# A four-layer graph network on one core: one index copy for four scatters, and transposed rows taken one group later

## The chip, the core and the metric

The kernel runs on one core of a Trainium2 chip. Its engines are TensorE (PE in the profile; its weight loads are PEld), VectorE (DVE), ScalarE (ACT), GpSimd (POOL) and SyncE (SP), which here only issues DMAs and waits. Each engine works through its own list of instructions in order; a wait on a semaphore holds up everything that stands behind it in that list. The metric is the device time of one execution in microseconds (us); less is better.

## What is computed

Four graph layers run one after another on a table `x` of 50,000 nodes with 128 features, along 25,000 edges that are sorted by their destination. Before each layer the rows are normalised and clipped at zero, and the layer's result is added to `x`:

```python
h = relu(layernorm(x)); x = x + relu(segment_sum(msg[edge_type, src], dst) + h @ W_loop + b)   # REL
h = relu(layernorm(x)); x = x + attention(h, src, dst)                                          # ATT
h = relu(layernorm(x)); x = x + sage(sage(h) -> layernorm -> relu) -> layernorm                 # SAGE0, SAGE1
h = relu(layernorm(x)); x = x + segment_sum(norm * (h @ W)[src], dst)                           # GCN
```

A SAGE step is `h @ W_self.T + mean(h[src] over dst) @ W_neigh.T + bias`. So there are five phases: REL, ATT, SAGE0, SAGE1, GCN.

## The kernel before

Every phase has an edge stage and then a node stage. The edge stage works in 49 rounds of four tiles of 128 edges: GpSimd gathers the rows of the edges' sources, the other engines turn them into one sum for each destination. The node stage works in 98 groups of 512 nodes (four rows on each partition): it loads a group, computes and stores it.

**The chased layers** are SAGE0, SAGE1 and GCN. Their edge stage leaves its sums in SBUF (`parked`). Then two things run at once: GpSimd scatters `parked` to the table `sums` in DRAM, 49 rounds of four indirect DMAs (`scatter_parked`), and the node stage runs behind it, group by group. SyncE holds a group's load of `sums` (L690, in `load_s`) until the rounds that reach into this group have landed: it reads the due round from SBUF into a register (L688, a TENSOR_LOAD) and waits for the semaphore that GpSimd counts up in `round_landed` (L830). One round covers the destinations of about two groups.

Each scatter needs its 128 row numbers in a column of `tidx`; GpSimd copies them there from `last_i`, one column for each tile (`copy_index`, L833), one tile ahead of the DMA that reads it (L844).

**The order on each engine in a node stage** is set by `run_steps`: a list of steps, each with a lag. In turn t of the loop a step with lag n works on group t - n, and the steps stand in the order of the list. For ScalarE the list is `stages` in its `node_phase`:

- `in_root`, `out_root`, `mid_root`: small square roots of variances (L1113, L1164, L1147), each waiting for VectorE's moments;
- `take_turned`: copies a group's transposed rows from PSUM to `n_ht` (L1139; L1136 in SAGE1), waiting for TensorE's transposes (L1377);
- `normalise`: four activations that write `n_h` (L1125), waiting in REL and GCN for VectorE's scales (`in_shifts`, L1845), then for the buffer. TensorE's transposes read `n_h`.

TensorE's list is `products`, lag 3 in REL and GCN and lag 2 in SAGE0, then `turn_rows` (the transposes), lag 1 or 0. `products` first waits for `n_ht`; in REL and SAGE0 it starts with a bias matmul (L1394), then come the matmuls L1401 and, outside SAGE0, L1404 that adds the scattered sums.

In REL, VectorE's `add_product` (L1866) takes the product of a group, and writes into one of four output slots; it waits until the store of the group four earlier has left that slot. SyncE's turn is load of x (L665, lag 0), load of sums (L690, lag 2, which waits until `products` four groups earlier has released the slot), store (L711, lag 9). During REL's node stage GpSimd also fetches, for ATT, the rows that are already stored (`fetch_dst`, L910, `park_dst`, L919); ATT's gathers stand behind that in GpSimd's list.

Of the kernel before, what the change touches and what calls it, by code (L numbers as in the profile page):

```python
# [103 lines left out]
def gnn_stack_kernel(nc, x, src, dst, edge_type, w_rel, w_loop, b_loop, w_q, w_k, w_v,  # L104
                     w_self0, w_neigh0, b0, w_self1, w_neigh1, b1, ln_g, ln_b, w_gcn, out):
    fp32 = mybir.dt.float32
    i32 = mybir.dt.int32
# [57 lines left out]
    with ctx:  # L165
        def sb(name, shape, dt=fp32):
            return ctx.enter_context(nc.sbuf_tensor(name, shape, dt))
# [75 lines left out]

        gidx = sb("gidx", [P, GOT, TPR], i32)
        didx = sb("didx", [P, 2, TPR], i32)
        tidx = sb("tidx", [P, 16], i32)
        sidx = sb("sidx", [P, GOT, TPR], i32)
        slot_keys = sb("slot_keys", [P, 2, 3, TPR], bf16)
        got = sb("got", [P, GOT, TPR, W])
# [224 lines left out]
        def parked_before(phase):  # L474

            return CHASED.index(phase) * ROUNDS
# [254 lines left out]
        def _(pool):  # L731
# [34 lines left out]
            for phase in range(5):  # L766
# [62 lines left out]
                    pool.wait_ge(scattered[b].sem, (parity_first(seg_index(phase), b) + r // 2 + 1) * 16 * TPR)  # L829
                    pool.sem_inc(rounds_landed.sem, 1)  # L830

                def copy_index(t):
                    nc.gpsimd.tensor_copy(tidx[:, t % 16:t % 16 + 1], last_i[:, t:t + 1])\  # L833
                        .then_inc(tidx_ready.sem, 1)

                def scatter_parked(r):
                    pool.wait_ge(parked_ready.sem, parked_before(phase) + r + 1)
                    for j in range(TPR):
                        t = r * TPR + j
                        if t + 1 < TILES:  # L840
                            copy_index(t + 1)
                        pool.wait_ge(tidx_ready.sem, CHASED.index(phase) * TILES + t + 1)
                        gate(pool)
                        pool.indirect_dma_start(  # L844
                            out=sums[:, :], out_offset=bass.IndirectOffsetOnAxis(ap=tidx[:, t % 16:t % 16 + 1], axis=0),
                            in_=parked[:, t, :], in_offset=None,
                            bounds_check=bound, oob_is_err=False).then_inc(scattered[r % 2].sem, 16)

# [24 lines left out]
                elif phase == REL:  # L873

                    run_steps(pool, [(gather, 0), (scatter, 5)], ROUNDS, GOT, behind=GOT)
                    pool.wait_ge(s_tails, 1)
                    pool.wait_ge(s_zero_sums, 16 * ZERO_COUNT)
                    for d in range(KEPT_ROUNDS):
                        scatter_held(d)
                        if d > 0:  # L880
                            held_landed(d - 1)
                    held_landed(KEPT_ROUNDS - 1)
                else:

                    run_steps(pool, [(gather, 0)], ROUNDS, GOT, behind=GOT)
                    if phase == SAGE1:
                        pool.wait_ge(turned.sem, turned.credit + (seg_index(phase) + 1) * ROUNDS)
                    else:
                        pool.wait_ge(h_ready.sem, h_ready.credit + normalised_before(phase) + ROUNDS)
                    gate(pool)  # L890
                    copy_index(0)
                    for r in range(ROUNDS):
                        scatter_parked(r)
                        if r > 0:
                            round_landed(r - 1)
                    round_landed(ROUNDS - 1)
# [47 lines left out]
        def _(act):  # L944
# [164 lines left out]
            def node_phase(phase):  # L1109
# [51 lines left out]
                def out_root(g):  # L1161
# [3 lines left out]
                        .then_inc(out_sd_ready.sem, 1)  # L1165

                stages = {
                    REL: [(in_root, 1), (out_root, 6), (take_turned, 2), (normalise, 1)],
                    ATT: [(out_root, 3)],
                    SAGE0: [(mid_root, 5), (take_turned, 1), (normalise, 0)],  # L1170
                    SAGE1: [(mid_root, 4), (take_turned, 1), (mid_normalise, 5)],
                    GCN: [(in_root, 1), (take_turned, 2), (normalise, 1)],
                }[phase]
                run_steps(act, stages, GROUPS, SLOTS)

# [823 lines left out]
```

## Time and profile before

| what | value |
|---|---|
| three runs | 3589.23, 3594.93 and 3595.39 us, median 3594.93 us |
| span of the profiled execution | 3593.4 us |
| busy share of the span | PE 68%, DVE 69%, ACT 48%, POOL 73% |
| REL, node stage | about 535 to 903 us of the span |
| SAGE0, scatters and node stage | about 2098 to 2408 us |
| SAGE1, scatters and node stage | about 2668 to 3028 us |
| GCN, scatters and node stage | about 3297 us to the end |

The median of the runs is 1.5 us above the span of the profiled execution. In the rows below `<-` after a time names what ended the wait, x and a number is a count, and two numbers after a bar are busy microseconds and mean nanoseconds of one. A name such as SPq is the part of an engine that issues instructions. The node stages are read one by one: the busy share over the whole span is an average over ten stages with different limits.

### The profile page before, as it was taken

The page shows a single profiled execution, that of the slowest core. Times are in us where ns is not written, and L with a number is a line of the kernel's source. Part 1 is how long each engine was busy: PE and PEld are TensorE (multiplying, and loading weights), DVE is VectorE, ACT ScalarE, POOL GpSimd, SP SyncE. Part 2 cuts the span into 40 slices and gives each one's busy share as a digit, 9 for nine tenths or more (in the row PEclk, how much of TensorE's full clock was granted, in tenths as well). Part 3 has the DMA queues.
Part 4 walks back from the last instruction along what each step waited for, and adds up shares of the span by engine and source line. Part 5 has one row for each costly group of instructions (what it writes and reads, how often), then busy time and mean ns, then how long its engine had stood idle before and what let it go on. Part 6 is the DMA issues. An engine that isn't in the chain of part 4 may idle for free.

```text
span 3593.4 us, 68130 instructions
## 1 busy us (share of the span) xinstructions
PE 2428.9 (68%) x14044; PEld 1914.2 (53%) x14044; DVE 2472.7 (69%) x10828; ACT 1721.3 (48%) x4561; POOL 2616.8 (73%) x2967
## 2 busy tenths in 40 slices
PE   5898968888466566620039887756668885666888
PEld 3444436666355555510038765545557674555777
DVE  6787868888455555438866668863439887556898
ACT  2333326677344444421124457751126654556787
POOL 5777757766788888855567778867778883777885
PEclk9999989999777777765556679985569998556999
DMA  7355547888343433448842259972239996223998
GB/s 264 121 211 220 214 143 235 255 254 245 70 65 60 62 62 62 62 89 284 284 144 52 52 165 311 306 249 52 52 91 352 337 338 225 53 52 99 314 319 283
DMA packets 328239, 638.56 MB, mean 178 GB/s; under 512 B 61072, under 2 KB 89776, under 8 KB 321992
## 3 DMA queue, kind: packets, MB, share of 16 engines
q1 hardware_dynamic: 233406, 501.99, 42.3%
q0 software_dynamic: 90944, 133.85, 16.6%
q10 hardware_dynamic: 3786, 1.65, 0.2%
q14 instruction: 76, 0.62, 0.1%
q8 instruction: 27, 0.44, 0.1%
HBM read 371.35 MB, written 277.50 MB: 181 GB/s over the span
## 4 chain that ended last, share of the span: by engine, by line
POOL 20%; issue 13%; DVE 6%; DMA 6%; ACT 5%; PE 2%; SPq 2%; POOLq 0%; DVEq 0%; ACTq 0%
POOL sums L844 9%; POOL got L788 7%; POOL tidx L833 3%; DMA got<-rowsg,gidx 3%; ACT n_h L1125 3%; DVE out_stats L1789 2%; DMA got<-rows,gidx 1%; PE bank L1261 1%; DVE out_mv L1796 1%; DMA ring<-rows 1%; ACT out_sd L1164 1%; ACT e_h L992 1%; PE bank L1377 1%; SPq L688 1%; DVE e_stats L1571 0%
## 5 line engine op out<-in xcount | busy, mean ns | idle before, releaser
L788 POOL DMA_INDIRECT got<-rows,gidx x588 | 601.7, 1023 | 242.4 <-issue 169.0
L844 POOL DMA_INDIRECT sums<-parked,tidx x588 | 586.9, 998 | 108.5 <-POOL tidx L833 92.4
L1125 ACT ACTIVATE n_h<-ring 128x128 f32<-128x128 f32 x1176 | 482.4, 482 | 72.6 <-DVE ring L1845 64.5
L1404 PE MATMUL bank<-ring,ident 128*128 128x128 f32 x2352 | 464.5, 280 | 0.0
L1271 PE MATMUL bank<-parked 128*128 128x512 f32 x784 | 369.6, 614 | 53.4 <-DVE parked L1663 46.8
L1261 PE MATMUL bank<-ident,e_h 128*128 128x128 f32 x588 | 138.3, 380 | 376.6 <-ACT e_h L992 375.0
L858 POOL DMA_INDIRECT attsums<-ring,sidx x196 | 313.1, 1598 | 79.4 <-issue 63.1
L1404 PEld LDWEIGHTS bank<-ring,ident 128*128 128x128 f32 x2352 | 366.5, 197 | 0.0
L1377 PE MATMUL bank<-ident,n_h 128*128 128x128 f32 x1176 | 200.2, 295 | 207.3 <-ACT n_h L1125 189.2
L1555 DVE COPY gidx<-src_i 128x4 int32 (+1 forms) x225 | 42.3, 188 | 425.8 <-DMA got<-rows,gidx 213.1
L1401 PE MATMUL bank<-w_t,n_ht 128*128 128x128 f32 x1568 | 285.3, 296 | 60.3 <-DMA ring<-sums 59.7
L1261 PEld LDWEIGHTS bank<-ident,e_h 128*128 128x128 f32 x588 | 94.2, 191 | 424.0 <-ACT e_h L992 349.7
L992 ACT ACTIVATE e_h<-got 128x128 f32<-128x128 f32 x588 | 242.0, 483 | 141.1 <-DMA got<-rows,gidx 94.6
L1401 PEld LDWEIGHTS bank<-w_t,n_ht 128*128 128x128 f32 x1568 | 222.2, 198 | 112.7 <-DMA ring<-sums 85.0
L910 POOL DMA_INDIRECT got<-rows,didx x196 | 197.1, 1005 | 101.9 <-issue 46.3
L1377 PEld LDWEIGHTS bank<-ident,n_h 128*128 128x128 f32 x1176 | 129.2, 145 | 261.2 <-ACT n_h L1125 242.9
L1271 PEld LDWEIGHTS bank<-parked 128*128 128x128 f32 x784 | 144.7, 195 | 214.3 <-issue 166.4
L788 POOL DMA_INDIRECT got<-rowsg,gidx x196 | 195.3, 997 | 85.6 <-issue 49.7
L1341 PE MATMUL bank<-ident,e_h 128*128 128x128 f32 x392 | 83.3, 351 | 254.5 <-ACT e_h L1065 254.5
L1139 ACT ACTIVATE n_ht<-bank 128x512 f32<-128x512 f32 x294 | 175.5, 597 | 166.0 <-PE bank L1377 161.3
L788 POOL DMA_INDIRECT got<-in_x_dram,gidx x196 | 198.1, 1010 | 73.2 <-issue 55.8
L1663 DVE SCALAR_TENSOR_TENSOR parked<-bank,e_ht 128x512 f32<-128x512 f32 x392 | 241.7, 679 | 6.0 <-issue 6.0
(195 smaller groups left out, 6658.7 us busy)
## 6 DMA issues: line engine op xcount, KB each, us to landing
ring<-sums SPq DMA_DIRECT2D x392, 264.0 KB
ring<-rows SPq DMA_DIRECT2D x343, 264.0 KB, 4.6
rows<-ring SPq DMA_DIRECT2D x294, 264.0 KB
ring<-attsums SPq DMA_DIRECT2D x98, 264.0 KB
rowsg<-ring SPq DMA_DIRECT2D x98, 264.0 KB
ring<-rowsg SPq DMA_DIRECT2D x98, 264.0 KB
sums<-parked SPq DMA_DIRECT2D x16, 1584.0 KB
attsums<-parked SPq DMA_DIRECT2D x16, 1584.0 KB
```

Of the source, the lines that this page charges most:

```text
L788: pool.indirect_dma_start(out=got[:, b, j, 0:width], out_offset=None, in_=table[:, :], in_offset=bass.IndirectOffsetOnAxis(ap=gidx[:, b, j ...
L844: pool.indirect_dma_start(out=sums[:, :], out_offset=bass.IndirectOffsetOnAxis(ap=tidx[:, t % 16:t % 16 + 1], axis=0), in_=parked[:, t, :] ...
L858: pool.indirect_dma_start(out=attsums[:, :], out_offset=bass.IndirectOffsetOnAxis(ap=sidx[:, b, j:j + 1], axis=0), in_=att_out[:, b, j, :] ...
L910: pool.indirect_dma_start(out=got[:, b, j, :], out_offset=None, in_=rows1[:, :], in_offset=bass.IndirectOffsetOnAxis(ap=didx[:, b, j:j + 1 ...
L992: last = nc.scalar.activation(e_h[:, b, j, :], got[:, c, j, 0:D], ACT.Relu, bias=got[:, c, j, COL_C:COL_C + 1], scale=got[:, c, j, COL_A:C ...
L1125: last = nc.scalar.activation(n_h[:, b, k, :], x_data(phase, g)[:, k, :], ACT.Relu, bias=x_col(phase, g, k, COL_C), scale=x_col(phase, g, ...
L1261: last = nc.tensor.transpose(bank[0][:, j * P:(j + 1) * P], rows, ident[:, :])
L1271: last = nc.tensor.matmul(bank[1][:, :], lhsT=w_rel_sb[:, rel, :], rhs=e_htm[:, b, rel, :], start=(rel == 0), stop=(rel == NREL - 1))
L1377: last = nc.tensor.transpose(bank[b][:, k * P:(k + 1) * P], rows, ident[:, :])
L1401: last = nc.tensor.matmul(o, lhsT=n_ht[:, b, k * P:(k + 1) * P], rhs=node_w[phase], start=(bias is None), stop=(not summed and k == K - 1))
L1404: last = nc.tensor.matmul(o, lhsT=ident[:, :], rhs=s_rows(phase, g)[:, k, 0:D], start=False, stop=(bias is None or k == K - 1))
L1663: last = nc.vector.scalar_tensor_tensor(out=e_htm[:, b, rel, :], in0=type_bank[b][:, :], scalar=float(rel), in1=e_ht[:, b, :], op0=ALU.is_ ...
```

## The change

Two edits. First, `copy_index` becomes `copy_indices`: GpSimd copies the four columns of a round at once, one round ahead, and waits once for them; then the four DMAs follow each other. `tidx` gets four slots of four columns in place of sixteen columns. Second, `take_turned` has a lag greater by one in three of ScalarE's lists: REL (2 to 3), SAGE0 (1 to 2) and GCN (2 to 3). SAGE1 and ATT keep theirs. The lists of TensorE, VectorE and SyncE are the same instruction for instruction.

```diff
-                def copy_index(t):
-                    nc.gpsimd.tensor_copy(tidx[:, t % 16:t % 16 + 1], last_i[:, t:t + 1])\
+                def copy_indices(r):
+                    nc.gpsimd.tensor_copy(tidx[:, r % 4, :], last_i[:, r * TPR:(r + 1) * TPR])\
                         .then_inc(tidx_ready.sem, 1)
 
                 def scatter_parked(r):
                     pool.wait_ge(parked_ready.sem, parked_before(phase) + r + 1)
+                    if r + 1 < ROUNDS:
+                        copy_indices(r + 1)
+                    pool.wait_ge(tidx_ready.sem, parked_before(phase) + r + 1)
+                    gate(pool)
                     for j in range(TPR):
                         t = r * TPR + j
-                        if t + 1 < TILES:
-                            copy_index(t + 1)
-                        pool.wait_ge(tidx_ready.sem, CHASED.index(phase) * TILES + t + 1)
-                        gate(pool)
                         pool.indirect_dma_start(
...
-                    REL: [(in_root, 1), (out_root, 6), (take_turned, 2), (normalise, 1)],
+                    REL: [(in_root, 1), (out_root, 6), (take_turned, 3), (normalise, 1)],
                     ATT: [(out_root, 3)],
-                    SAGE0: [(mid_root, 5), (take_turned, 1), (normalise, 0)],
+                    SAGE0: [(mid_root, 5), (take_turned, 2), (normalise, 0)],
                     SAGE1: [(mid_root, 4), (take_turned, 1), (mid_normalise, 5)],
-                    GCN: [(in_root, 1), (take_turned, 2), (normalise, 1)],
+                    GCN: [(in_root, 1), (take_turned, 3), (normalise, 1)],
```

GpSimd at the first scatters of SAGE0, right behind its last gather (L788); before:

```order
L788 DMA got<-rows,gidx 128x132 x4
L833 COPY tidx<-last_i 128x1 x2
L844 DMA sums<-parked,tidx 50257x132
L833 COPY tidx<-last_i 128x1
L844 DMA sums<-parked,tidx 50257x132
L833 COPY tidx<-last_i 128x1
L844 DMA sums<-parked,tidx 50257x132
L833 COPY tidx<-last_i 128x1
```

and now:

```order
L788 DMA got<-rows,gidx 128x132 x4
L833 COPY tidx<-last_i 128x4 x2
L844 DMA sums<-parked,tidx 50257x132 x4
L833 COPY tidx<-last_i 128x4
L844 DMA sums<-parked,tidx 50257x132 x4
```

Between two scatters of a round no copy is left; a copy stands only between rounds.

ScalarE at the start of REL's node stage, where the lag shows (the first `n_ht` is that of group 0); before:

```order
L1113 ACTIVATE in_sd<-in_mv,eps_col 128x4
L1125 ACTIVATE n_h<-ring 128x128 x4
L1113 ACTIVATE in_sd<-in_mv,eps_col 128x4
L1139 ACTIVATE n_ht<-bank 128x512
L1125 ACTIVATE n_h<-ring 128x128 x4
L1113 ACTIVATE in_sd<-in_mv,eps_col 128x4
```

and now:

```order
L1113 ACTIVATE in_sd<-in_mv,eps_col 128x4
L1125 ACTIVATE n_h<-ring 128x128 x4
L1113 ACTIVATE in_sd<-in_mv,eps_col 128x4
L1125 ACTIVATE n_h<-ring 128x128 x4
L1113 ACTIVATE in_sd<-in_mv,eps_col 128x4
L1139 ACTIVATE n_ht<-bank 128x512
```

The copy of group 0 stands behind the `normalise` of group 1 and the root of group 2. In the loop the kinds follow each other as before, but each `n_ht` is that of one group earlier. In SAGE0, likewise, from

```order
L1125 ACTIVATE n_h<-ring 128x128 x4
L1139 ACTIVATE n_ht<-bank 128x512
L1125 ACTIVATE n_h<-ring 128x128 x4
L1139 ACTIVATE n_ht<-bank 128x512
L1125 ACTIVATE n_h<-ring 128x128 x4
```

to

```order
L1125 ACTIVATE n_h<-ring 128x128 x8
L1139 ACTIVATE n_ht<-bank 128x512
L1125 ACTIVATE n_h<-ring 128x128 x4
L1139 ACTIVATE n_ht<-bank 128x512
L1125 ACTIVATE n_h<-ring 128x128 x4
```

Eight activations, those of two groups, now stand ahead of the first copy.

## Rows read from the trace of the kernel before

**Rows 1.** The page's chain that ended last: share of the span by line.

```profile
POOL sums L844 9%; POOL got L788 7%; POOL tidx L833 3%; DMA got<-rowsg,gidx 3%; ACT n_h L1125 3%; DVE out_stats L1789 2%; DMA got<-rows,gidx 1%; PE bank L1261 1%; DVE out_mv L1796 1%; DMA ring<-rows 1%; ACT out_sd L1164 1%; ACT e_h L992 1%; PE bank L1377 1%; SPq L688 1%; DVE e_stats L1571 0%
```

**Rows 2.** SyncE's waits in SAGE0's fill, 2108 to 2135: us in total, times, longest.

```profile
SPq L690 <- POOLq L830: 276.7, 5, 266.6
```

**Rows 3.** SyncE's waits in the rest of SAGE0's scatters, 2135 to 2385.

```profile
SPq L690 <- POOLq L830: 8.3, 13, 2.5
```

**Rows 4.** SyncE's waits in the middle of SAGE1's node stage, 2700 to 2950.

```profile
SPq L665 <- PE bank L1377: 0.7, 2, 0.5
SPq L690 <- POOLq L830: 0.4, 2, 0.2
```

**Rows 5.** SyncE's waits in the middle of GCN's node stage, 3350 to 3550.

```profile
SPq L690 <- POOLq L830: 1.0, 4, 0.3
```

**Rows 6.** SyncE's waits in the whole of GCN's node stage, 3300 to the end.

```profile
SPq L690 <- POOLq L830: 278.4, 11, 269.7
...
SPq L440 <- PE bank L1404: 5.5, 8, 1.4
```

**Rows 7.** SyncE's register loads, SAGE0, 2150 to 2350: duration ns min/median/max, first, last start.

```profile
L688 SPq TENSOR_LOAD <-due_i x68: 266/674/1134, 2149.8 to 2349.6; - x68
```

**Rows 8.** The same in GCN, 3350 to 3550.

```profile
L688 SPq TENSOR_LOAD <-due_i x69: 263/653/1222, 3351.8 to 3548.3; - x69
```

**Rows 9.** SyncE's register loads in REL's node stage, 560 to 900.

```profile
L682 SPq TENSOR_LOAD <-due_i x88: 263/269/473, 564.3 to 887.0; - x88
```

**Rows 10.** GpSimd by line in SAGE0's scatters, 2098 to 2385: busy us, mean ns, idle before.

```profile
L844 POOL DMA_INDIRECT sums<-parked,tidx x196 | 194.4, 992 | 35.9 <-POOL tidx L833 30.9 <-issue 4.8 <-DMA sums<-parked,tidx 0.2
L833 POOL COPY tidx<-last_i 128x1 int32<-128x1 int32 x196 | 55.8, 285 | 3.8 <-ACT e_h L992 3.3
```

**Rows 11.** GpSimd by line in GCN's scatters, 3297 to 3558.

```profile
L844 POOL DMA_INDIRECT sums<-parked,tidx x193 | 189.2, 980 | 35.0 <-POOL tidx L833 29.9 <-issue 5.1
L833 POOL COPY tidx<-last_i 128x1 int32<-128x1 int32 x191 | 37.2, 195 | 0.6
```

**Rows 12.** GpSimd by line in the whole span: scatters without copies, and four-column copies.

```profile
L822 POOL DMA_INDIRECT sums<-parked,last_i x48 | 46.7, 972 | 14.6 <-issue 12.8 <-DMA sums<-parked,last_i 1.8
...
L901 POOL COPY didx<-dst_i 128x4 int32 (+1 forms) x49 | 9.0, 184 | 4.5 <-DMA sums<-parked,last_i 4.5
```

**Rows 13.** Timeline of GCN's node stage: start us, duration, instruction, idle before it.

```profile
3453.33 0.60 ACT L1139 ACTIVATE n_ht<-bank 128x512 f32<-128x512 f32 x1 [0.56 <-PE bank L1377]
...
3453.53 0.13 DVE L1845 SCALAR_TENSOR_TENSOR ring<-in_mv,ring 128x4 f32<-128x4 f32 x1
...
3453.82 1.64 ACT L1125 ACTIVATE n_h<-ring 128x128 f32<-128x128 f32 x4
...
3455.36 0.29 ACT L1113 ACTIVATE in_sd<-in_mv,eps_col 128x4 f32<-128x4 f32 x1
...
3456.40 0.13 DVE L1845 SCALAR_TENSOR_TENSOR ring<-in_mv,ring 128x4 f32<-128x4 f32 x1
```

**Rows 14.** VectorE's waits in REL's node stage, 560 to 900.

```profile
DVE ring L1866 <- DMA rows<-ring: 44.4, 57, 2.0
```

**Rows 15.** Timeline of REL's node stage: one way round, from product to product.

```profile
692.96 0.39 PE L1394 MATMUL bank<-bias_bf,ones_bf 3*128 3x512 bf16 x1
...
696.64 0.37 SPq L711 DMA_DIRECT2D rows<-ring  x1
...
701.29 0.69 DVE L1866 SCALAR_TENSOR_TENSOR ring<-bank,ring 128x512 f32<-128x512 f32 x1 [1.61 <-DMA rows<-ring]
...
702.20 1.65 ACT L1125 ACTIVATE n_h<-ring 128x128 f32<-128x128 f32 x4 [1.70 <-DVE ring L1845]
...
703.94 0.28 ACT L1164 ACTIVATE out_sd<-out_mv,eps_col 128x4 f32<-128x4 f32 x1
...
704.48 0.39 PE L1394 MATMUL bank<-bias_bf,ones_bf 3*128 3x512 bf16 x1
```

**Rows 16.** GpSimd's waits late in REL's node stage, 740 to 900.

```profile
POOL got L910 <- SPq L718: 24.9, 15, 3.2
```

More of the change, by code:

```diff
@@ L245, in gnn_stack_kernel @@
         didx = sb("didx", [P, 2, TPR], i32)
-        tidx = sb("tidx", [P, 16], i32)
+        tidx = sb("tidx", [P, 4, TPR], i32)
         sidx = sb("sidx", [P, GOT, TPR], i32)
@@ L837, in scatter_parked @@
                     pool.wait_ge(parked_ready.sem, parked_before(phase) + r + 1)
+                    if r + 1 < ROUNDS:
+                        copy_indices(r + 1)
+                    pool.wait_ge(tidx_ready.sem, parked_before(phase) + r + 1)
+                    gate(pool)
                     for j in range(TPR):
                         t = r * TPR + j
-                        if t + 1 < TILES:
-                            copy_index(t + 1)
-                        pool.wait_ge(tidx_ready.sem, CHASED.index(phase) * TILES + t + 1)
-                        gate(pool)
                         pool.indirect_dma_start(
-                            out=sums[:, :], out_offset=bass.IndirectOffsetOnAxis(ap=tidx[:, t % 16:t % 16 + 1], axis=0),
+                            out=sums[:, :], out_offset=bass.IndirectOffsetOnAxis(ap=tidx[:, r % 4, j:j + 1], axis=0),
                             in_=parked[:, t, :], in_offset=None,
@@ L890, in _ @@
                     gate(pool)
-                    copy_index(0)
+                    copy_indices(0)
                     for r in range(ROUNDS):
```

## The prediction, made before the changed kernel ran

> **What bounds the kernel now.** I read the chain of work that ended last first, then the waits of SyncE stage by stage, then the timelines. The chain puts 9% of the span on the chased scatters (L844) and 3% on their index copies (L833), 12% together [rows 1], and that is the bait: it suggests that GpSimd sets the chased node stages. The chain follows an engine back through its own list whenever that engine ended a wait, so it stays on GpSimd for a whole stage after one short wait. SyncE's own waits say who is really late. Behind the fill SyncE waits for a landed round 8.3 us in the 250 us of SAGE0 [rows 3], 0.4 us in 250 us of SAGE1 [rows 4] and 1.0 us in 200 us of GCN [rows 5]. So SyncE hardly waits at all: its list is full, and it is the bound of SAGE1, of GCN, and nearly of SAGE0. Its pace: 68 groups in the 200 us of SAGE0, 2.94 us each [rows 7], and 69 in GCN, 2.90 us each [rows 8]. In GCN the compute loop happens to run at the same pace: from one `in_shifts` to the next, 3453.53 to 3456.40, 2.87 us [rows 13].
>
> REL is different. There VectorE waits 57 times, 44.4 us, for a store to leave its slot [rows 14]. The ring behind it: a product starts (bias matmul at 692.96), SyncE waits for its end and issues an older group's store (696.64), the store lands and VectorE adds (701.29), `normalise` runs (702.20), the transposes, and the product of three groups later starts at 704.48 [rows 15]. That is 11.52 us for three groups, 3.84 us a group, and the stage's mean is (887.0 - 564.3) / 87 = 3.71 us [rows 9].
>
> **Edit 1, the index copies.** Before, two scatters are a DMA of 0.98 us, a copy of 0.195 us and an idle 35.0 / 193 = 0.18 us apart, 1.36 us in GCN [rows 11]. The copy isn't free time that is won: REL's scatters that have no copy between them still idle 12.8 / 42 = 0.30 us (42 of the 48 are inside a round's issue) [rows 12]. So a tile without its copy costs 0.98 + 0.30 = 1.28 us and wins 0.08 us, not 0.38. A round keeps one copy, of four columns: the same form for `didx` takes 0.184 us [rows 12]. For SAGE0, where copies take 0.285 us, GpSimd's 49 rounds go from 194.4 + 55.8 + 35.9 = 286.1 us, 5.84 a round [rows 10], to 194.4 + 49 x (0.285 + 0.18) + 147 x 0.30 = 261 us, 5.33 a round. For GCN 5.42 goes to 5.2 [rows 11].
>
> What that is worth goes by SyncE. A round serves two groups. In SAGE0 GpSimd's 5.84 us stand against SyncE's two turns, 2 x (2.94 less its waits of about 0.08) = 5.72 us: GpSimd is the slower by a little, and will be the faster by 0.4. So the 8.3 us of waits [rows 3] go; what is late next is SyncE itself, and nothing more comes. In the fill SyncE waits 276.7 - 266.6 = 10.1 us in four waits, while no stores are issued yet [rows 2]; these shrink by the 0.2 to 0.5 us of a round, 1.5 us in all. **SAGE0: -9.8 us** (bounds 0, if the round stays as it is, and -18.4, all of both). In GCN the fill waits are 278.4 - 269.7 = 8.7 us in ten [rows 6]; five rounds at 0.2 us give **-1 us**. In SAGE1 SyncE waits for nothing that changes [rows 4]: -0.5 us, between +3 (denser scatters beside its loads) and -3.
>
> **Edit 2, `take_turned` later.** In GCN the copy to `n_ht` waits 0.56 us for the transposes, and `normalise` starts 0.1 us later than `in_shifts` (end 3453.66) would let it [rows 13]; the copy now falls into the gap behind the root (end 3455.65), which is idle today. The compute loop goes from 2.87 to 2.77 us; but SyncE's pace is 2.90, so in the middle of the stage this is covered and worth nothing. It counts only at the end, when the scatters are over and SyncE waits for products, 5.5 us in 8 waits [rows 6]: **-2.5 us**, bounds 0 and -5.5. In SAGE0 the same edit empties a wait of ScalarE that SyncE's pace covers: 0.
>
> In REL it costs. Today `n_ht` is ready a turn before its product asks, and the product starts with the end of the transposes (704.48). Then the copy will stand behind two roots; the second ends at 703.94 + 0.28 = 704.22, the copy takes 0.60 us as in GCN [rows 13], overlapping the root by some 0.1, so the product starts near 704.75, 0.27 us later [rows 15]. `products` waits ahead of its bias matmul, so that is late too, and behind it SyncE's turn with the store. The delay enters the ring once in three groups: 98 x 0.27 / 3 = 8.8 us if the ring binds always; it binds in 57 of 88 groups [rows 9, 14], which gives **+5.7 us**. It reaches the end: GpSimd's fetch for ATT waits 24.9 us for stored rows late in the stage [rows 16], so it moves with them. Bounds 0 (all in slack) and +8.8.
>
> **The sum**: -9.8 - 1 - 0.5 - 2.5 + 5.7 = -8.1 us. The span is 3593.4 and the median of the runs 1.5 us above it, so I add to the median: 3594.9 - 8.1 = 3586.8, say 3587 us.
>
> **Rivals.** (a) *SyncE's turn gets shorter.* Its register load takes 0.65 to 0.67 us at the median in the chased stages and 0.27 in REL [rows 7 to 9], where SyncE has waited just ahead of it. If the load falls once the other engines are quicker, SAGE0 can go to GpSimd's 5.33 / 2 = 2.67 us and GCN to 2.77: 98 x 0.27 = 26.5 us in SAGE0 in place of the 8.3 above, and 98 x 0.13 = 12.7 us in GCN in place of the 2.5. That is 28.4 us more than the forecast, 3558 us. Against it: SyncE has no waits in front of the load today and gets none by this change. The Trainium skill, "DMA: Bandwidth & Descriptors", section "Latency and other measured facts", speaks against it as well: it gives a `tensor_load` a floor of about 600 ns, by which SyncE's turn can't shorten at all and GCN's middle stays. The trace agrees with the size under load, not with the word floor: 262 to 269 ns occur. Chance 0.10.
>
> (b) *Slower: the late copy is paid by each group.* If TensorE, held 0.27 us ahead of every product, also starts every transpose later, the delay enters each turn and not each third: 98 x 0.27 = 26.5 us in REL, less the 13.8 of the other terms: 3608 us. It decides from 13.8 / 98 = 0.14 us a group. Against it: TensorE idles ahead of its transposes today, waiting for `normalise`, and that slack takes the delay. Chance 0.12.
>
> (c) *The scatters don't get faster.* If the 0.30 us between two DMAs grows without the copy, or the scatter's own DMAs lengthen, SAGE0 and the fills give nothing: 3594.9 + 5.7 - 2.5 = 3598 us. For it: 0.30 us is from another scatter [rows 12]. Chance 0.20.
>
> The forecast keeps 0.58. Its own spread is about 6 us either way, from the bounds of SAGE0, GCN's end and REL.
>
> **How the numbers follow.** A measurement of this kernel tells about 0.2%, 7.2 us, from no change, so faster means under 3587.7 and slower over 3602.1. Of the forecast's 0.58 some 0.34 lie under 3587.7 and 0.24 within; (a) is faster, 0.10; (c) gives 0.16 within and 0.04 slower; (b) 0.02 within and 0.10 slower. In sum: faster 0.44, same 0.42, slower 0.14. The range leaves out (a) and most of (b): 3572 to 3603.
>
> **What would show it.** Right: copies fall from 588 to 147 and scatters of a round follow at 1.28 us; SyncE's waits for L830 in SAGE0 behind the fill go to near zero and its pace there stays near 2.87 us; GCN's middle keeps 2.88 to 2.90 us a group while ScalarE's wait for the transposes is gone; REL's node stage is longer by some 6 us and its products wait for `n_ht`. Wrong: a register load well under 0.6 us in GCN, REL as long as before or shorter, or scatters at 1.36 us a tile.

## The result, and the profile after

The changed kernel takes 3580.76 us (median of 10 runs, 3575.43 to 3585.59), the kernel before 3591.15 us on the same chip (10 runs, 3585.18 to 3597.91). The ratio is 0.9973, 95% interval 0.9963 to 0.9983: 10 us, or 0.27%, faster. 3587 us had been predicted, with a range of 3572 to 3603. The sum came out near; the runs below show that its terms lay in other places than they were put.

The chain of waits of the changed kernel is of no help. It ends in GCN's last product, is followed back over 2% of the span, and doesn't reach the scatters at all (compare [rows 1]):

```profile
PE bank L1401 1%; PE bank L1404 1%; PE bank L1377 0%; DVE ring L1951 0%; ACT n_h L1125 0%; DVEq L165 0%
```

So the stages are read one by one. First GpSimd by line in SAGE0's scatters, 2098 to 2385 (busy us, mean ns, idle before), against [rows 10]:

```profile
L844 POOL DMA_INDIRECT sums<-parked,tidx x196 | 198.1, 1011 | 58.0 <-issue 53.3 <-DMA sums<-parked,tidx 4.0 <-POOL tidx L833 0.7
L833 POOL COPY tidx<-last_i 128x4 int32<-128x4 int32 x49 | 12.0, 246 | 3.2 <-ACT e_h L992 3.2
```

The copies cost 12.0 us in place of 55.8, and the idle time ahead of the scatters grew from 35.9 to 58.0: in the trace 0.30 us (the median) lie in front of each of the 148 scatters that follow another one, as the 0.30 us of [rows 12] said, and 0.17 us in front of each of the 48 that follow a copy. A round is 5.44 us on average, after 5.84. The scatters themselves got longer, 1011 ns after 992; more on that below.

SyncE's waits in SAGE0's fill, the start of the stage in which the first rounds land, 2098 to 2135 (us in total, times, longest), against [rows 2]:

```profile
SPq L690 <- POOLq L830: 274.8, 5, 264.1
```

and in the rest of the scatters, 2135 to 2385, against the 8.3 us of [rows 3]:

```profile
SPq L690 <- POOLq L830: 5.1, 8, 2.1
SPq L711 <- DVE ring L1914: 2.1, 6, 0.4
```

The waits in the fill did not shrink: 274.8 - 264.1 = 10.7 us after 10.1. What moved is the beginning. First and last start of the scatters and of the loads of sums in SAGE0, by line (name, count, duration min/median/max in ns, first to last start in us), of before:

```profile
L844 POOL DMA_INDIRECT sums<-parked,tidx x196: 967/980/1527, 2099.2 to 2383.3; - x196
...
L690 SPq DMA_DIRECT2D ring<-sums x98: 327/333/342, 2107.8 to 2391.6; - x98
```

and after:

```profile
L844 POOL DMA_INDIRECT sums<-parked,tidx x196: 964/974/1513, 2100.7 to 2365.9; - x196
...
L690 SPq DMA_DIRECT2D ring<-sums x98: 327/333/343, 2106.9 to 2386.2; - x98
```

The first load of sums starts 2107.8 - 2099.2 = 8.6 us behind the first scatter before, and 2106.9 - 2100.7 = 6.2 us after. This 2.4 us is the same in SAGE1 and GCN. The timeline shows why. Before, the round's four scatters are over at 2104.22, but the signal for it (L830, at 2107.7) stands in GpSimd's list behind the four scatters of the next round, each with a wait for its copy:

```profile
2103.24 0.98 POOL L844 DMA_INDIRECT sums<-parked,tidx  x1 [0.16 <-POOL tidx L833]
...
2107.24 0.98 POOL L844 DMA_INDIRECT sums<-parked,tidx  x1 [0.16 <-POOL tidx L833]
2107.76 0.33 SPq L690 DMA_DIRECT2D ring<-sums  x1
```

After, the signal stands behind the next round's four scatters as well, but only the first of these has a wait in front of it. The first round ends at 2104.61 + 0.97 = 2105.58, the signal is given at 2106.9, ahead of the second of the four, and the load starts at 2106.92 with the next round under way:

```profile
2104.61 0.97 POOL L844 DMA_INDIRECT sums<-parked,tidx  x1 [0.30 <-issue]
2105.57 0.20 POOL L833 COPY tidx<-last_i 128x4 int32<-128x4 int32 x1
2105.94 0.98 POOL L844 DMA_INDIRECT sums<-parked,tidx  x1 [0.17 <-issue]
2106.92 0.33 SPq L690 DMA_DIRECT2D ring<-sums  x1
2107.23 0.97 POOL L844 DMA_INDIRECT sums<-parked,tidx  x1 [0.30 <-issue]
```

In GCN's middle, 3340 to 3540, SyncE still waits little, 3.3 us in 13 waits [rows 5], and the loop of the compute engines is 2.81 us (from one `in_sd` to the next in the timeline, 3453.31 to 3456.12) after 2.87 [rows 13]:

```profile
3453.31 0.28 ACT L1113 ACTIVATE in_sd<-in_mv,eps_col 128x4 f32<-128x4 f32 x1
...
3453.50 0.57 ACT L1139 ACTIVATE n_ht<-bank 128x512 f32<-128x512 f32 x1
...
3454.35 0.13 DVE L1845 SCALAR_TENSOR_TENSOR ring<-in_mv,ring 128x4 f32<-128x4 f32 x1
...
3456.12 0.28 ACT L1113 ACTIVATE in_sd<-in_mv,eps_col 128x4 f32<-128x4 f32 x1
```

`n_ht` no longer waits for the transposes, as the edit meant. In REL the new wait is there, at the product. TensorE's and VectorE's waits, 560 to 900, against [rows 14]:

```profile
PE bank L1394 <- ACT n_ht L1139: 21.8, 80, 0.4
...
DVE ring L1866 <- DMA rows<-ring: 49.5, 63, 1.9
```

and GpSimd waits 34.4 us for stored rows where it waited 24.9 [rows 16]. First to last start of its fetches for ATT (L910): 593.9 to 926.5 before, 588.6 to 927.4 after, so 332.6 us became 338.8.

**By stage.** The table gives what each trace shows: REL by GpSimd's fetches for ATT (first start to last end), SAGE0 and SAGE1 from their first scatter to the first scatter of the next chased stage (so the next edge stage is in it), GCN from its first scatter to the end of the span; all in us. The ratios are of the runs; they leave out three slow executions of 4000 to 4539 us, one of the lags alone and two of REL's lag alone. Experiments are named by what they change; they come in the next section.

| kernel | REL | SAGE0 | SAGE1 | GCN | ratio to before |
|---|---|---|---|---|---|
| before | 333.6 | 569.4 | 624.4 | 300.4 | 1 |
| the change | 339.8 | 560.5 | 621.5 | 295.8 | 0.9973 |
| copies alone | 331.8 | 565.7 | 621.4 | 299.6 | 0.9985 |
| lags alone | 345.1 | 565.5 | 628.2 | 300.8 | 1.0005 |
| change, REL's lag back | 333.3 | 561.2 | 622.7 | 298.0 | 0.996 |
| REL's lag alone | 337.3 | 568.0 | 628.1 | 300.9 | 1.0024 |
| SAGE0's lag alone | 328.4 | 565.2 | 625.3 | 301.0 | 0.999 |
| four copies at a round's head | 329.6 | 568.3 | 622.9 | 300.6 | 1.0001 |
| copies alone, SAGE0's multiply in four | 330.8 | 560.4 | 620.5 | 300.2 | 0.9975 |
| before, half the due rounds | 331.4 | 572.2 | 604.5 | 300.0 | 0.9959 |
| REL's lag back, half the due rounds | 332.6 | 557.4 | 595.2 | 293.9 | 0.9858 |
| REL's lag back, store first | 321.3 | 558.8 | 623.9 | 302.4 | 0.9937 |
| change, store first | 322.0 | 560.1 | 623.6 | 297.9 | 0.9925 |
| both, REL's lag back | 320.7 | 550.5 | 599.5 | 292.8 | 0.9828 |

One trace's stage is good to some 2 us: columns of kernels that don't differ there show it (SAGE1 624.4, 625.3, 628.1 and 628.2 with the old copies). GCN with both edits spreads more, 295.8 to 302.4. The profiled run of the lags alone lay 11 us over its median, so its REL of 345.1 may be high.

### The profile page after: what moved, and what is told of

Same layout as the page of the kernel before. It is cut to its first block and busy times, and to the rows that moved or that the text cites. A ratio compares the mean times of both kernels' runs of the same rounds, so it can differ in the third digit from the quotient of the medians.

```text
span 3578.6 us, 67226 instructions
## 1 busy us (share of the span) xinstructions
PE 2439.0 (68%) x14044; PEld 1908.9 (53%) x14044; DVE 2465.4 (69%) x10828; ACT 1711.0 (48%) x4561; POOL 2513.9 (70%) x2526
## 5 line engine op out<-in xcount | busy, mean ns | idle before, releaser
L788 POOL DMA_INDIRECT got<-rows,gidx x588 | 602.0, 1024 | 251.5 <-issue 168.0
L844 POOL DMA_INDIRECT sums<-parked,tidx x588 | 604.1, 1027 | 173.2 <-issue 159.3
L1261 PEld LDWEIGHTS bank<-ident,e_h 128*128 128x128 f32 x588 | 94.3, 191 | 424.1 <-ACT e_h L992 354.9
L910 POOL DMA_INDIRECT got<-rows,didx x196 | 196.9, 1005 | 108.2 <-issue 45.2
L788 POOL DMA_INDIRECT got<-rowsg,gidx x196 | 195.3, 996 | 95.5 <-issue 50.6
L788 POOL DMA_INDIRECT got<-in_x_dram,gidx x196 | 198.1, 1011 | 72.8 <-issue 55.4
L807 POOL DMA_INDIRECT sums<-psum_out,sidx x148 | 146.0, 987 | 98.1 <-ACT psum_out L1031 54.5
```

What stands on the lines that cost most here:

```text
L788: pool.indirect_dma_start(out=got[:, b, j, 0:width], out_offset=None, in_=table[:, :], in_offset=bass.IndirectOffsetOnAxis(ap=gidx[:, b, j ...
L844: pool.indirect_dma_start(out=sums[:, :], out_offset=bass.IndirectOffsetOnAxis(ap=tidx[:, r % 4, j:j + 1], axis=0), in_=parked[:, t, :], i ...
L910: pool.indirect_dma_start(out=got[:, b, j, :], out_offset=None, in_=rows1[:, :], in_offset=bass.IndirectOffsetOnAxis(ap=didx[:, b, j:j + 1 ...
L1261: last = nc.tensor.transpose(bank[0][:, j * P:(j + 1) * P], rows, ident[:, :])
```

## The experiments

**1 to 4: the edits apart.** Copies alone is the change with the three old lags:

```diff
-                    REL: [(in_root, 1), (out_root, 6), (take_turned, 3), (normalise, 1)],
+                    REL: [(in_root, 1), (out_root, 6), (take_turned, 2), (normalise, 1)],
-                    SAGE0: [(mid_root, 5), (take_turned, 2), (normalise, 0)],
+                    SAGE0: [(mid_root, 5), (take_turned, 1), (normalise, 0)],
-                    GCN: [(in_root, 1), (take_turned, 3), (normalise, 1)],
+                    GCN: [(in_root, 1), (take_turned, 2), (normalise, 1)],
```

> The change's first edit alone: GpSimd copies a round's four indices at once, the three lags of ScalarE are as before. Theory (the first edit gives all of the gain in the chased stages, the second costs 5.7 us in REL and gives a little at GCN's end): REL's node stage is as long as before the change, the first load of sums comes 6.2 us behind the first scatter in all three chased stages as with both edits, SAGE0 is about 8 us shorter, SAGE1 about 2.8, GCN 2.4 to 3.5: 13 to 15 us less than before the change, a ratio of 0.9958 to 0.9964. Rival (the chased stages need the later copy of transposed rows as well): SAGE0 and GCN give under half of it, 4 to 6 us less than before in all. Rival (the difference in REL between the two profiles is not of the second edit): REL is longer here too, 10 us less than before in all.

Measured: 0.9985 (0.9976 to 0.9994), some 5 us less than before. The theory fell, its first rival held. The first load comes 6.2 us behind the first scatter, SAGE1 has all of its gain, but SAGE0 only 3.7 us of the change's 8.9, GCN under 1. GpSimd in SAGE0, 2094 to 2390, shows what happened to the time that the copies gave back:

```profile
L844 POOL DMA_INDIRECT sums<-parked,tidx x196 | 210.8, 1075 | 57.0 <-issue 51.7 <-DMA sums<-parked,tidx 4.6 <-POOL tidx L833 0.7
```

The scatters grew from 992 to 1075 ns, and a round takes 5.75 us in the median, exactly as before the change. That is twice the pace of `n_ht`, 2.876 us. ScalarE waits for the transposes at every group, in 2146 to 2346:

```profile
L1139 ACT ACTIVATE n_ht<-bank 128x512 f32<-128x512 f32 x69 | 41.2, 597 | 39.5 <-PE bank L1377 39.5
```

and TensorE's transposes wait for `n_h` (55.8 us in 67 waits): a closed loop of `normalise`, transposes, copy, with almost nothing from outside in it.

The lags alone (the same three numbers changed in the kernel before):

> The change's second edit alone: the three lags are greater by one, GpSimd copies one index ahead of each scatter as before. Theory: REL's node stage is 5.7 us longer, SAGE0 as long as before the change, the first load of sums still 8.6 us behind the first scatter, GCN's end 1 to 2.5 us earlier: 3 to 5 us more than before, ratio 1.0009 to 1.0014. Rival (the later copy pays in SAGE0 or GCN too, by an early start of other work): the sum is zero or below. Rival (the 27 us case, each group of REL pays): 20 us more or worse.

Measured: 1.0005 (0.9996 to 1.0014), 2 us more. REL pays, but SAGE0 is 3.9 us shorter: the edit that was put at nothing there is worth as much as the copies. GCN alone with the later copy gains nothing.

The change with REL's lag back at 2:

> Both edits, but the lag in REL is 2 again. Theory: REL's node stage goes back by 5.7 us, all else as with both edits: 16 us less than before the change, ratio 0.9955, REL's products no longer wait for n_ht and the stores' waits of VectorE stay about 44 us. Rival (REL's loss is hidden behind its neighbour stage or is chance): 10 us less, as with both edits.

Measured: 0.996 (0.9948 to 0.9973), 14 us less than before. REL is back at 333.3 us, the theory holds.

The kernel before with REL's lag at 3:

> The kernel of before with one number changed: the lag in REL is 3. Theory: REL's node stage alone is longer, by 5.7 us (0.27 us once in three groups where the ring of product, store, add and transpose binds), total 5 to 6.5 us more, ratio 1.0014 to 1.0018; nothing moves in the chased stages. Rival (each group pays 0.27 us): 26 us more, ratio 1.007. Rival (all in slack): no difference.

Measured: 1.0024 (1.0013 to 1.0034), 8.6 us more. The direction is as expected, and the 26 us of a delay paid by each group are excluded. The size lies over the 5 to 6.5 us, but its interval, 4.7 to 12.2 us, takes them in.

**5: SAGE0's lag alone**, in the kernel before:

```diff
-                    SAGE0: [(mid_root, 5), (take_turned, 1), (normalise, 0)],
+                    SAGE0: [(mid_root, 5), (take_turned, 2), (normalise, 0)],
```

> The kernel of before with one number changed: the lag of take_turned in SAGE0 is 2. Theory of the prediction (SAGE0 goes by GpSimd's rounds of 5.84 us and SyncE's list, the wait of ScalarE for the transposes is covered): no difference in SAGE0, rounds stay at 5.75 us in the median. Theory formed from the first four runs (SAGE0 goes by a closed loop of ScalarE and TensorE, normalise, transposes, copy to n_ht, of 2.876 us a group, and GpSimd's 5.75 us a round is twice that loop and not GpSimd's own pace): n_ht comes every 2.72 to 2.78 us in the median, a round takes 5.4 us in the median although all its index copies are there, SAGE0 is 4 to 5 us shorter, ratio 0.9986 to 0.9989.

Measured: 0.999 (0.998 to 1.0); SAGE0 4.2 us shorter, rounds 5.67 us in the median, and `n_ht` every 2.89 us. The prediction's zero fell. The new theory has the 4 us right; its pace did not come here. The lags alone, whose SAGE0 is the same program, show `n_ht` every 2.75 us and rounds of 5.43 us in the median, in a stage of the same length (565.5 us): the two medians move from trace to trace, and the stage's length is the safer measure. With the loop opened ScalarE waits for the loads of x instead, in 2140 to 2340:

```profile
ACT n_h L1125 <- DMA ring<-rows: 39.0, 49, 3.0
```

so SyncE's list is next in line, at almost the same pace. SAGE0's limits lie close to each other, and lifting one gives a few microseconds.

**6: four copies at the round's head**, with the old lags:

```diff
-                    nc.gpsimd.tensor_copy(tidx[:, r % 4, :], last_i[:, r * TPR:(r + 1) * TPR])\
-                        .then_inc(tidx_ready.sem, 1)
+                    for j in range(TPR):
+                        nc.gpsimd.tensor_copy(tidx[:, r % 4, j:j + 1], last_i[:, r * TPR + j:r * TPR + j + 1])\
+                            .then_inc(tidx_ready.sem, 1)
...
-                    pool.wait_ge(tidx_ready.sem, parked_before(phase) + r + 1)
+                    pool.wait_ge(tidx_ready.sem, (parked_before(phase) + r + 1) * TPR)
```

> The first edit with four copies of one column each at the head of a round in place of one of four columns; the lags of before. As many copies as before the change, but no wait between two scatters of a round. Theory (the first load of sums comes 2.4 us earlier because GpSimd's signal for a landed round no longer stands behind the waits for single copies): it comes 6.2 to 6.9 us behind the first scatter in all three chased stages, and a round of GCN takes 5.7 to 5.8 us; about the time of the first edit alone, 0 to 3 us more. Rival (the fewer copies make it earlier): 8 us or more, as before the change.

Measured: 1.0001 (0.9991 to 1.001). First and last scatter (here L845) and load in SAGE0:

```profile
L845 POOL DMA_INDIRECT sums<-parked,tidx x196: 964/972/1496, 2094.7 to 2377.3; - x196
...
L690 SPq DMA_DIRECT2D ring<-sums x98: 327/333/343, 2101.0 to 2385.8; - x98
```

The first load comes 6.3 us behind the first scatter with as many copies as before: the 2.4 us belong to the place of the signal among the waits, not to the number of copies. The price of the three more copies a round is the rest, some 6 us against copies alone (1.0001 after 0.9985). That is more than the 0 to 3 us expected; GCN's rounds, at 5.50 us in the median, are shorter than the 5.7 to 5.8 us expected.

**7: the multiply that holds up the scatters.** In the traces of before, of the change and of copies alone, a scatter behind the first six rounds of a stage takes over 1.01 us only if it starts inside one of VectorE's TENSOR_TENSOR instructions with both inputs in SBUF. Timeline of copies alone, SAGE0:

```profile
2239.96 0.68 DVE L1914 TENSOR_TENSOR ring<-n_t,mid_a 128x512 f32<-128x512 f32 x1
...
2240.20 1.29 POOL L844 DMA_INDIRECT sums<-parked,tidx  x1 [0.31 <-issue]
...
2241.85 0.98 POOL L844 DMA_INDIRECT sums<-parked,tidx  x1 [0.16 <-issue]
...
2242.84 0.67 DVE L1914 TENSOR_TENSOR ring<-n_t,mid_a 128x512 f32<-128x512 f32 x1
...
2243.14 1.22 POOL L844 DMA_INDIRECT sums<-parked,tidx  x1 [0.30 <-issue]
```

There, behind the first six rounds, 70 scatters start inside L1914 and take 1.24 us on average, 102 others take 0.97 to 0.98 on average, those that start inside L1900 among them, whose other input is in PSUM. The experiment takes that instruction away, on top of copies alone:

```diff
-                    nc.vector.tensor_tensor(rows[:, :, 0:D], n_t[:, g.mod(DEEP), :, :],
-                                            mid_a[:, g.mod(2), :].unsqueeze(2).to_broadcast([P, K, D]), ALU.mult)\
-                        .then_inc(row_ready.sem, 1)
+                    for k in range(K):
+                        last = nc.vector.tensor_scalar(rows[:, k, 0:D], n_t[:, g.mod(DEEP), k, :],
+                                                       mid_a[:, g.mod(2), k:k + 1], None, ALU.mult)
+                    last.then_inc(row_ready.sem, 1)
```

> The first edit alone (lags of before), and in SAGE0 VectorE's multiply of n_t by a broadcast of mid_a, one instruction with both inputs in SBUF, is four instructions that take mid_a as a scalar for each partition and have one SBUF input. With the first edit alone every scatter of SAGE0 that started inside that multiply took 1.24 us and every other one 0.97 to 0.98, and a round took 5.75 us, twice the loop of ScalarE and TensorE. Theory (the multiply holds up a scatter that starts inside it, and so ties GpSimd to the loop; the loop, not GpSimd, sets SAGE0): a round falls to 5.2 to 5.35 us in the median, n_ht still comes every 2.876 us, SAGE0 is as long as with the first edit alone, the last load of sums 288 to 290 us behind the first scatter; ratio 0.9975 to 0.9985. Rival (GpSimd's rounds set SAGE0): the last load comes at 280 to 283 us, ratio 0.996 or below. Rival (scatters are long at that point of the loop for another reason, the transfers of SyncE beside them): a round stays at 5.75 us.

Measured: 0.9975 (0.9965 to 0.9986). GpSimd in SAGE0, 2094 to 2390:

```profile
L844 POOL DMA_INDIRECT sums<-parked,tidx x196 | 192.8, 984 | 56.9 <-issue 50.9 <-DMA sums<-parked,tidx 5.2 <-POOL tidx L833 0.7
```

and the first and last load of sums, by their line:

```profile
L690 SPq DMA_DIRECT2D ring<-sums x98: 327/333/343, 2100.5 to 2376.7; - x98
```

The hold-up is shown: scatters are back at 984 ns and a round at 5.23 us. That VectorE got cheaper is no rival: it is busy 189.05 of 200 us (2140 to 2340), after 173.98 with copies alone. `n_ht` still comes every 2.875 us in the median. But the rest of the theory fell: the last load comes 2376.7 - 2094.3 = 282.4 us behind the first scatter, not 289, and SAGE0 is 5.3 us shorter than with copies alone (560.4 after 565.7). The loop is a floor, and the traces read as if GpSimd, tied to it at the same pace, never caught up after a late round; SyncE waited 9.5 us for rounds behind the fill with copies alone, and 1.5 us here (2135 to 2380):

```profile
SPq L690 <- POOLq L830: 1.5, 5, 0.4
```

So both set SAGE0, and with copies alone GpSimd was slow because of VectorE.

**8 and 9: is SyncE's list the bound?** SyncE reads the due round for every second group only, that of the group behind it; first in the kernel before, then in the change with REL's lag back:

```diff
-                        base = rounds_landed.credit + parked_before(phase)
-                        due = sp.value_load(due_i[0:1, CHASED.index(phase), at(g)], min_val=base, max_val=base + ROUNDS)
-                        sp.wait_ge(rounds_landed.sem, due)
+                        if g.mod(2) == 0:
+                            base = rounds_landed.credit + parked_before(phase)
+                            due = sp.value_load(due_i[0:1, CHASED.index(phase), bass.ds(g.scaled(1, 1), 1)], min_val=base, max_val=base + ROUNDS)
+                            sp.wait_ge(rounds_landed.sem, due)
```

> The kernel of before with SyncE reading the due round only for every second group; index copies and lags as before the change. Theory (SyncE's full list bounds SAGE1 alone by much; SAGE0 goes by the loop of ScalarE and TensorE, 2.876 us a group, and GCN by the same loop, which SyncE's list of 2.90 only just covers): SAGE1 28 us shorter as it was with the change, SAGE0 and GCN within 3 us of before, ratio 0.991 to 0.993. Rival (SyncE's list alone bounds all three, as the prediction read it): SAGE0 and GCN are shorter by 5 us or more each as well, ratio 0.988 or below.

> Both edits with REL's lag back at 2, and SyncE reads the due round only for every second group, that of the group behind it, so that an even group waits for its neighbour's rounds too. It takes half of SyncE's register loads away, 0.33 us a group in the chased stages. Theory (with the later copies SyncE's full list is the bound of the chased stages, 2.90 us a group in SAGE0 and GCN, 3.5 in SAGE1): SAGE0 goes to about 2.75 us a group, GCN to 2.82, SAGE1 to 3.2 to 3.3; 20 us less than without it, of which the fills give back up to 1.5 us each: ratio to before 0.990 to 0.992. Rival (transfers or the compute engines set the pace, SyncE's list is only just not late): within 3 us of the kernel without it, ratio 0.996.

Measured: 0.9959 (0.9944 to 0.9974) in the kernel before, less than expected, 0.9858 (0.9838 to 0.9877) with the change and REL's lag back, which is 36 us less than without it (0.996). In the kernel before only SAGE1 moves, by 20 us. GCN stands still: SyncE, in 3330 to 3530, waits for products that it used to reach just in time, while ScalarE waits for the transposes as ever:

```profile
SPq L440 <- PE bank L1405: 51.4, 66, 1.2
...
ACT n_ht L1140 <- PE bank L1378: 37.4, 67, 0.6
```

and SAGE0 too, where SyncE waits 34.2 us for GpSimd (2150 to 2350):

```profile
SPq L691 <- POOLq L831: 34.2, 27, 6.6
```

The rival, which is how the prediction read the profile, falls for GCN and SAGE0. SAGE1 gave less than the 28 us of the theory, since GpSimd's rounds of 6.2 to 6.3 us hold it next (17.4 us of waits, 2690 to 2960). With the change rounds are 6.0 us, and SAGE1 gives 27.5 us, until VectorE is busy 190.5 of 200 us; SAGE0 and GCN give about 4 each. The theory of the second run had SAGE0 at 2.75 us a group and 20 us in all; SAGE0 stays at 2.9, held by GpSimd (26.7 us of waits, 2150 to 2350). The first edit, SAGE0's lag and GCN's are worth more with the shorter list: from 0.9959 to 0.9858 is 36 us, where 1 to 0.996 was 14.

**10 and 11: REL's ring.** SyncE's turn in REL with the store ahead of the load of sums, first with lag 2, then with the change's lag 3:

```diff
                 stages = [(load_x, 0), (load_s, s_lag), (load_x2, 5), (store, store_lag)]
+                if phase == REL:
+                    stages = [(load_x, 0), (store, store_lag), (load_s, s_lag)]
```

> Both edits with REL's lag back at 2, and SyncE's turn in REL is load of x, store, load of sums, so that a store no longer stands behind the wait for a product. Theory (REL goes by the ring of product, SyncE's late store, VectorE's add, normalise, transposes): VectorE's waits for a store to leave its slot fall from 44 us to under 15, REL's node stage is 8 to 13 us shorter until GpSimd's fetches of 6.55 us a round hold ATT, ratio to before 0.9925 to 0.9938. Rival (the store is late for another reason, or GpSimd's fetch for ATT ends at the same time anyway): within 3 us of the kernel without it, ratio 0.996.

> Both edits with all three lags greater by one as in the change, and in REL SyncE's turn is load of x, store, load of sums. Theory (the later copy costs REL 4 to 8 us through the ring, in which SyncE's store waits behind the end of a product): with the store out of the ring the later copy costs under 2 us, the time is that of the kernel with REL's lag at 2 and the store first, ratio 0.9932 to 0.9944. Rival (the later copy costs its 0.27 us in another way, in each group's compute): 5 us or more above that kernel, ratio 0.995 or above.

Measured: 0.9937 (0.9919 to 0.9955) with lag 2, 0.9925 (0.991 to 0.9941) with lag 3. VectorE's waits for a store (here L1868), 560 to 900, lag 2:

```profile
DVE ring L1868 <- DMA rows<-ring: 6.0, 10, 0.9
```

and with lag 3, TensorE's waits (560 to 880) behind it:

```profile
DVE ring L1868 <- DMA rows<-ring: 11.2, 23, 1.4
...
PE bank L1396 <- ACT n_ht L1141: 23.9, 88, 0.5
```

REL falls to 321.3 and 322.0 us. TensorE waits for `n_ht` as long as in the change, 23.9 us, and it costs the kernel nothing any more, as the theory said. But that is no proof that all of the cost went through SyncE's store, since the gain stops at GpSimd's fetches, as expected: from 740 to 900 GpSimd waits for stored rows 0.3 us (lag 2) and 0.9 us (lag 3), and its last fetch ends 60 and 57 us behind the last product, where it was 30 us before. What is late among the products no longer shows in the time. The first and last product of REL, by the weight load of its bias matmul (here L1396), lag 2 and lag 3:

```profile
L1396 PEld LDWEIGHTS bank<-bias_bf,ones_bf x98: 90/90/98, 538.0 to 852.9; 3*128 3x128 bf16 x98
...
L1396 PEld LDWEIGHTS bank<-bias_bf,ones_bf x98: 90/90/98, 537.6 to 857.2; 3*128 3x128 bf16 x98
```

That is 314.9 and 319.6 us: the later copy still costs the products 4.7 us. With the old store it cost them 10.5 us on average (365.4 in the three kernels with lag 3, 354.9 in the eight with lag 2). So by the traces about half of the cost went through the store, as the prediction's ring had it, and the rest is hidden behind GpSimd.

**12: both in one kernel** (half the due rounds, the store first, REL's lag at 2):

> Both edits with REL's lag at 2, SyncE reads every second due round and in REL stores ahead of the load of sums: the two gains found so far in one kernel. Theory (they lie in different stages, 36 us in the chased ones and 8 to 9 in REL): they add, ratio 0.983 to 0.985, 3532 to 3538 us. Rival (one takes from the other): 0.986 or above.

Measured: 0.9828 (0.9814 to 0.9841), 3529.5 us in the median, by the ratios 52 us faster than the change and 62 faster than before. The gains add.

## Where the prediction was right and where it was wrong

**What a copy is worth: right.** A scatter without its copy follows at 0.97 + 0.30 = 1.27 us (predicted 1.28), a round of GCN takes 5.17 us in the median (predicted 5.2).

**The fills: wrong.** The prediction let four waits shrink by 0.2 to 0.5 us each. They stayed. It had not seen that GpSimd's signal for a landed round stood behind the waits for single copies; with these gone the first load comes 2.4 us earlier, in three stages. Only experiment 6 tells this from the cheaper copies.

**SAGE0, -9.8: the total near (-8.9), the split wrong.** The failed step is the one that took 5.84 us a round [rows 10] for GpSimd's own pace, made of 0.98 + 0.285 + 0.18 a tile, and then set the lag at nothing because SyncE's pace covered it. The long copies, 0.285 us against 0.195 in GCN [rows 11], were the mark of the hold-up by VectorE and not the price of a copy. In the trace of before, behind the first six rounds, the 75 copies that start inside L1914 take 0.41 us on average, the 84 that start inside L1900 or while no instruction of VectorE runs 0.19:

```profile
2200.35 0.19 POOL L833 COPY tidx<-last_i 128x1 int32<-128x1 int32 x1
...
2201.36 0.67 DVE L1914 TENSOR_TENSOR ring<-n_t,mid_a 128x512 f32<-128x512 f32 x1
2201.68 0.40 POOL L833 COPY tidx<-last_i 128x1 int32<-128x1 int32 x1
```

Copies alone gave 3.7, the lag alone 4.2, together 8.9. Of the 8.3 us of SyncE's waits that were to go, 5.1 are still there. So it is luck that the term came near: a gain put too high and a gain put at nothing make it up. ScalarE's waits for the transposes stood in the trace of before (2150 to 2350) and were read as covered:

```profile
ACT n_ht L1139 <- PE bank L1377: 39.3, 66, 1.1
```

**SAGE1, -0.5: -2.9**, of which 2.4 us are the first load's, which nothing there takes back. (Seven kernels with a round's copies at its head and full register loads show 622.4 us on average, four without 626.5; what is over the 2.4 us is not accounted for.) Here SyncE's list was the bound as the prediction said: with fewer register loads SAGE1 alone got much shorter (experiments 8 and 9).

**GCN, -3.5: -4.6 in the profile** (its fill waits and the waits for products at the end are as before [rows 6], 9.0 us in ten and 5.3 in 14), but the other three kernels with both edits show 302.4, 298.0 and 297.9 against 300.4, so some -2 is nearer. The step "SyncE's pace covers the middle" is wrong in its reason: SyncE could go faster at once (experiment 8), the compute loop could not. Nor did the middle keep its 2.88 to 2.90 us a group: the loop went to 2.81. Why the later copy alone gives nothing here and both together some 2 us was not settled; it is within the spread of the traces.

**REL, +5.7: the mechanism right in part, the size perhaps too small.** TensorE waits 0.27 us a product (21.8 / 80), as worked out, and it waits in nearly every group, where the prediction let the ring bind in 57 of 88. The two traces of before and after differ by 6.2 us. Eight kernels with lag 2 and the old store show 328.4 to 333.6 us, 331.4 on average, three with lag 3 339.8, 345.1 and 337.3: some 9 us. The runs say 8.6, with an interval of 4.7 to 12.2 (experiment 4), and 4.7 between the change and the change with REL's lag back. So 5.7 is not refuted, and the upper bound of 8.8 is as well borne out. If the size was too small, the discount by VectorE's 57 waits is the term to doubt. The traces bear out the ring of the store for about half of the delay's cost (experiments 10 and 11).

**The rivals.** SyncE's register load did not get short [rows 7, 8]: 651 and 643 ns in the median in SAGE0 and GCN, after 674 and 653; REL's delay was not paid by each group, which would have been 26 us. Rival (c), the scatters don't get faster, came half true: in SAGE0 with copies alone the scatters grew to 1075 ns and a round stayed at 5.75 us in the median; with the lag as well a round fell to 5.24.

**The total.** The four stages of the two traces add up to 6.2 - 8.9 - 2.9 - 4.6 = -10.2 us, and the medians differ by 10.4, where -8.1 was said; of the 6 us by which the time itself came in lower, 3.8 are the base, 3591.15 us over ten runs in place of 3594.9 over three. The spans of the two traces differ by more, 14.8 us: in the trace of before the scatters ahead of REL's fetches (L822), which the change leaves alone, ended 4.4 us later. That the total came near rests in part on terms that missed in both directions.

## What to carry to other kernels

Where several engines run at the same pace, ask which of them could go faster alone: a pace that is exactly twice another one's may be borrowed, as GpSimd's was here, and a full list that waits for nothing is not yet the bound. Look for a wait that closes a loop (A waits for B at every turn, and B for A), and treat a signal that stands behind other waits as late, however quick the work it reports. When a delay stops costing anything, look at what sets the stage's end now: here one swap of two DMA issues made REL 12 us shorter and the late copy free, the latter in part because GpSimd's fetches had become the last to end.

## What the runs showed of the hardware

A GpSimd scatter that starts inside a VectorE TENSOR_TENSOR of 128x512 with both inputs in SBUF takes 1.15 to 1.44 us (the average by line and trace) in place of 0.97 to 0.98 (L1914 in SAGE0, L1925, L1934 and L1942 in SAGE1); inside one whose other input is in PSUM, a BATCH_NORM_STATS2, GCN's SCALAR_TENSOR_TENSOR L1951 or GCN's short TENSOR_TENSOR L1836 (128x4, 0.17 us) it does not. With copies alone a scatter inside L1914 grows by what is left of L1914 at its start, less about 0.12 us; those that start in its last 0.12 us don't grow. L1914 itself takes 672 to 678 ns in all its 93 records there, whether a scatter runs beside it or not. The Trainium skill, "SBUF — State Buffer", section "Who interferes with whom", has the rule that a VectorE instruction with two SBUF inputs contends with a GpSimd instruction that reads SBUF, and that the order of issue decides who blocks. The traces and experiment 7 agree for the scatter that comes second; the other order doesn't show in L1914's records. The single-input multiply that took its place held scatters up by far less, 1.01 us on average for the 52 that started inside it.

Two scatters without anything between them still stand 0.30 us apart in the median (148 of SAGE0 after the change), and 0.36 us with a copy of 0.19 us between them (GCN before), so most of a small copy is hidden in time that passes anyway.

A register load of SyncE takes 0.27 us in the median in GCN where SyncE has waited just before (experiment 8, 3330 to 3530), and 0.76 us in SAGE1 of the same kernel, where each load follows 0.1 to 0.3 us behind the DMA that SyncE issued last (in GCN over 1 us lie between the two):

```profile
L689 SPq TENSOR_LOAD <-due_i x34: 263/270/648, 3334.7 to 3525.0; - x34
...
L689 SPq TENSOR_LOAD <-due_i x42: 268/757/1000, 2691.6 to 2959.0; - x42
```

That the length goes by what SyncE issued ahead of it is an inference from these two rows; it wasn't tried by itself.
